# Redrawing a two-part transformer kernel: 64-column pieces in short tiles, earlier first rows, one multiplication per head

**Profile.** How to read it: one execution, slowest core, us unless ns; L and a number is a source line. 1 busy time by engine, 2 the same in 40 slices (tenths; PEclk the granted TensorE clock), 3 DMA queues, 4 the chain that set the end, 5 groups by cost and what they waited for, 6 DMA issues and landing times. The chain is left out here.

```text
span 260.4 us, 8017 instructions; the slowest of 8 cores (256.9 to 260.4 us)
## 1 busy us (share of the span) xinstructions
PE 242.8 (93%) x2999; PEld 169.4 (65%) x2999; DVE 188.7 (72%) x469; ACT 149.5 (57%) x321; POOL 132.4 (51%) x151
## 2 busy tenths in 40 slices
PE   7798999999999999996899999999889999999792
PEld 7676664565656565784465867865667666785582
DVE  0778996989998979168699878566595989644241
ACT  1394317567577558701468579546578757934433
POOL 8201723576984666932578658407135558734010
PEclk9689957999999999999799999999999999999997
DMA  6996000000000000000021100010100010201000
GB/s 139 296 348 225 8 0 1 3 3 4 3 4 0 3 4 3 3 3 0 3 63 43 23 3 23 3 43 1 43 20 3 3 42 15 52 3 41 3 0 25
DMA packets 3902, 9.77 MB, mean 38 GB/s; under 512 B 647, under 2 KB 1451, under 8 KB 3610
## 3 DMA queue, kind: packets, MB, share of 16 engines
q1 hardware_dynamic: 3722, 8.94, 12.1%
q10 hardware_dynamic: 144, 0.33, 0.5%
HBM read 6.57 MB, written 0.30 MB: 26 GB/s over the span
## 5 line engine op out<-in xcount | busy, mean ns | idle before, releaser
L1044 ACT ACTIVATE second<-bank 128x464 f32<-128x464 f32 x80 | 39.8, 563 | 26.7 <-PE bank L686 23.1
L1543 POOL TENSOR_TENSOR third<-second 128x580 f32<-128x580 f32 x30 | 42.5, 1416 | 24.5 <-ACT second L1044 11.3
L1255 DVE TENSOR_REDUCE max_part<-bank 116x1 f32<-116x512 f32 x80 | 50.3, 681 | 4.9 <-PE bank L656 4.4
L1559 POOL TENSOR_TENSOR first<-first 128x512 f32<-128x512 f32 (+1 forms) x20 | 25.6, 1281 | 17.8 <-DVE first L1384 17.8
L685 PE MATMUL bank<-q,k 128*128 128x464 f16 (+1 forms) x128 | 32.1, 302 | 0.0
L686 PE MATMUL bank<-q,k 128*128 128x464 f16 (+1 forms) x128 | 32.0, 300 | 0.0
L801 PE MATMUL bank<-ffn,rows_hT 128*128 128x512 f32 (+1 forms) x60 | 31.4, 626 | 0.5 <-DVE rows_hT L1369 0.5
L1566 POOL TENSOR_TENSOR first<-first,local_rinv 128x512 f32<-128x512 f32 (+1 forms) x20 | 20.6, 1042 | 10.0 <-DVE local_rinv L1405 9.2
L1573 POOL TENSOR_TENSOR local_diag<-mask,local_neg_max 128x256 bf16<-128x256 bf16 (+1 forms) x20 | 12.5, 634 | 24.3 <-DVE local_neg_max L1410 24.2
L152 PE MATMUL bank<-ones 128*128 128x128 f32 x122 | 19.4, 323 | 1.1 <-DVE ones L1184 1.1
L685 PEld LDWEIGHTS bank<-q,k 128*128 128x128 f16 x128 | 13.1, 103 | 11.3 <-issue 5.1
(11 more groups left out here) (187 smaller groups left out, 515.6 us busy)
## 6 DMA issues: line engine op xcount, KB each, us to landing
ffn<-in_ffn SPq DMA_DIRECT2D x2, 1668.0 KB, 16.5
v_cross<-v_own SPq DMA_DIRECT2D x18, 130.0 KB, 2.3
mla_vo<-in_mla_vo SPq DMA_DIRECT2D x1, 644.0 KB, 8.4
first<-in_rope SPq DMA_DIRECT2D x1, 640.0 KB, 17.4
early<-in_early ACTq DMA_DIRECT2D x1, 321.5 KB, 6.7
x<-in_x_own SPq DMA_DIRECT2D x1, 320.0 KB, 6.5
first<-in_mla_qk SPq DMA_DIRECT2D x1, 260.0 KB, 7.2
wmod<-in_wmod SPq DMA_DIRECT2D x1, 256.0 KB, 7.5
```

What stands on the lines that cost most here:

```text
L1044: act.activation(out, of, ACT.Exp).then_inc(bank.free, 1)
L1255: dve.tensor_reduce(max_part[0:T, u % 2, t, j:j + 1], bank.data[0:T, :], AX.X, ALU.max, negate=True).then_inc(bank.free, 1)
L1543: pool.tensor_tensor(sums[:, SLOT[u, n], :], before, probs[:, part[k + 1], :], ALU.add).then_inc(sum_step, 1)
L1559: pool.tensor_tensor(both, both, flat(rot_sin[0:t.w, t.two, i]), ALU.add).then_inc(added[i], 1)
```

**Starting point.**

| what | before |
|---|---|
| median of three runs | 261.75 us |
| profiled execution, time / span of the slowest core | 262.26 / 260.4 us |
| spans of all cores | 256.9 to 260.4 us |
| mean granted clock, all cores | 0.952 to 0.974 of full speed |
| busy: TensorE, VectorE, ScalarE, GpSimd | 242.8, 188.7, 149.5, 132.4 us |
| 60 to 100 us (global attention): TensorE, VectorE busy | 39.95, 36.52 of 40 us |
| 131 to 160 us (first local layer): TensorE, VectorE busy | 28.67, 26.87 of 29 us |
| 160 to 200 us: TensorE, VectorE busy | 38.26, 26.04 of 40 us |
| 200 to 230 us: TensorE, VectorE busy | 28.96, 25.59 of 30 us |
| 245 to 261 us (end): TensorE busy | 9.05 of 16 us |

**Reference program.**

```python
mod = (_silu(L0_c) @ L0_wmod).reshape(L0_c.shape[0], 6, 1, -1)
sa, ca, ga, sb, cb, gb = (mod[:, 0], mod[:, 1], mod[:, 2], mod[:, 3], mod[:, 4], mod[:, 5])
h = _layernorm(x, axis=-1) * (1 + ca) + sa
x = x + ga * attention(h)            # 8 heads over 1024 keys, latent (32 + 32 columns), softmax
h = _layernorm(x, axis=-1) * (1 + cb) + sb
for l in range(2):                   # two local layers
    s = shift_token(h)
    q, k, v = split(s @ wqkv[l])     # 8 heads of 64; q, k normalised, scaled, rotated
    o = local_attention(q, k, v)     # windows of 64 queries over 128 keys, masked softmax
    h = h + o @ wo[l]
    t = layernorm(shift_token(h)) * lg[l] + lb[l]
    a, g = split(t @ w1[l] + b1[l])
    h = h + (a * gelu(g)) @ w2[l] + b2[l]
x = x + gb * h
```

**Patch.** Four things change together. In short tiles the second block of queries takes 64 columns instead of 4 in the maxima, the maxima's shift and the weighing of values. For the heads 0 to 6 the result is multiplied by the inverse sums in one instruction on 128 partitions, and four transfers put its quarters into `o_stack`. The layer norm behind the attention is computed for tile 0 ahead of the others, as `centre` and `norm` on VectorE; GpSimd's part in it is dropped. Warm-up products move (4 before the first transposes and 8 before `absorb_q` become 11 and none), and all planned times and banks are new.

```diff
+        self.whole = [slice(c * WIN, (c + 1) * WIN) for c in range(BLOCKS)]
...
+LAST_PARTS = (range(0, 1), range(1, NTL - 1), range(NTL - 1, NTL))
+SETTLE = (range(0, 1), range(1, NTL))
+parts_of = lambda stack: LAST_PARTS if stack + 1 == H // STACK else PARTS
...
                 if j == 0:
-                    keep_warm(pe, g, bank.data, 4)
+                    keep_warm(pe, g, bank.data, 11)
...
-                pe.wait_ge(early_in, 16)
-                keep_warm(pe, g, bank.data, 8)
                 pe.wait_ge(mla_qk_in, 16)
...
+                for n in range(2):
+                    pe.wait_ge(o_moved[n], 64 * len(range(n, min((stack + 1) * STACK, H - 1), 2)))
-                for n, t in enumerate(PARTS[i]):
+                for n, t in enumerate(parts_of(stack)[i]):
...
-                    for c, b in enumerate(t.blocks):      # maxima
+                    for c, b in enumerate(t.whole):
...
-                for c, b in enumerate(t.blocks):          # shift
+                for c, b in enumerate(t.whole):
...
-                    for c, b in enumerate(t.blocks):      # weigh
+                    for c, b in enumerate(t.whole):
...
+                if u < H - 1:                             # share_out
+                    wait(dve, o_moved[u % 2], 64 * (u // 2))
+                    div = dve.tensor_tensor(o_quads[:, u % 2, :], bank.data[:, o_part], inverse[:, :], ALU.mult).then_inc(bank.free, 1)
+                    return
...
+            def statistics(k):
+                for i in ((0,), (1, 2))[k]:
+                    use["output", LAST_STACK, i].wait_read(dve)
+                for t in SETTLE[k]:
+                    dve.bn_stats(stats2[0:WIDTHS[t], t, :], g.x[0:WIDTHS[t], t, :]).then_inc(stat2_done, 1)
...
+            def centre(t):
+                w = WIDTHS[t]
+                dve.wait_ge(stat2_done, 2 * SETTLE[min(t, 1)].stop)
+                dve.scalar_tensor_tensor(out=g.r[0:w, t, :], in0=g.x[0:w, t, :], scalar=g.mv2[0:w, t, 0:1], in1=g.mod[0:w, 2, :],
+                                         op0=ALU.subtract, op1=ALU.mult).then_inc(centred, 1)
+
             def norm(t):
-                dve.wait_ge(rstd_step2, 3)
-                dve.tensor_scalar(row, g.x[0:w, t, :], g.mv2[0:w, t, 0:1], g.rstd2[0:w, t:t + 1], ALU.subtract, ALU.mult).then_inc(normed, 1)
-                if t == 0:
-                    dve.wait_ge(normed, 1)
-                    dve.tensor_tensor(row, row, g.mod[0:w, 2, :], ALU.mult).then_inc(r_step, 1)
-                    dve.wait_ge(r_step, 1)
-                    dve.tensor_tensor(row, row, g.mod[0:w, 1, :], ALU.add).then_inc(rows_ready, 1)
+                dve.wait_ge(rstd_step2, 3 * min(t, 1) + 3)
+                dve.wait_ge(centred, t + 1)
+                dve.scalar_tensor_tensor(out=row, in0=row, scalar=g.rstd2[0:w, t:t + 1], in1=g.mod[0:w, 1, :], op0=ALU.mult, op1=ALU.add).then_inc(rows_ready, 1)
...
-            def modulate(t):
...
+            def stack_up(u):
+                use["values_of", u].wait_read(sp)
+                for j in range(4):
+                    sp.dma_start(o_stack[u % STACK * DC:(u % STACK + 1) * DC, u // STACK, j * QQ:(j + 1) * QQ],
+                                 o_quads[DC * j:DC * (j + 1), u % 2, :]).then_inc(o_moved[u % 2], 16)
```

More of the change, by code:

```diff
@@ L182 @@
[L182 to L211, removed]
@@ L295 @@
[L295 to L300 removed]
+    wq_rope=(11.70,),
@@ new lines @@
+    wq_rope_low=(12.97,),
+    absorb_q=(9.71,),
+    wq_hi=(14.28,),
+    wq_low=(15.47,),
+    k_three=(19.51,),
+    silu_cb=(19.11,),
+    rows_out=(25.87,),
+    values=(18.62,),
+    values_out=(20.92,),
+    absorb_out=(22.46,),
+    bias_add=(28.32,),
+    gains=(34.84,),
+    gate_output=(64.06,),
+    gate_down=(81.45,),
+    stats=(7.25, 11.50),
+    root=(9.21, 12.85),
+    newton1=(9.78, 13.75),
+    down_q=(14.18, 14.67),
+    cq_hi=(15.28, 15.66),
+    cq_low=(16.27, 16.69),
+    down_k=(15.16, 17.76),
@@ new lines @@
+    k_hi=(16.24, 18.93),
+    k_low=(17.11, 20.24),
+    k_two=(16.98, 19.67),
+    mod_rows=(24.42, 25.04),
+    gate=(41.67, 44.32),
+    absorb=(21.38, 21.81),
+    bias=(22.89, 26.01),
+    shift=(35.73, 39.60),
+    shift_add=(39.11, 44.12),
+    gain_up=(86.17, 88.97),
+    statistics=(109.24, 111.34),
+    roots=(109.70, 112.63),
+    deviations=(110.31, 113.23),
+    xn=(10.47, 10.73, 10.98, 11.24, 12.72, 14.44, 14.70, 14.96, 15.21),
+    turn1=(11.69, 13.17, 16.03),
+    modulate1=(13.29, 13.97, 16.88),
@@ new lines @@
+    rope=(41.02, 42.87, 62.21, 93.13),
+    query=(17.36, 17.30, 17.56, 22.60, 28.29, 27.06, 43.82, 44.02, 53.06, 50.05, 61.88, 58.24, 67.40, 78.63, 75.83, 84.53),
+    query_hi=(17.83, 17.57, 18.38, 26.37, 29.15, 28.90, 45.15, 46.15, 53.48, 50.32, 62.56, 58.51, 69.07, 78.90, 76.71, 84.80),
+    query_lo=(18.53, 17.98, 19.32, 28.09, 31.17, 30.34, 46.77, 47.96, 54.22, 51.97, 64.37, 59.73, 70.00, 82.76, 78.43, 85.20),
+    join=(27.40, 39.02, 44.23, 56.10, 64.28, 76.06, 85.43, 90.54),
+    rows=(27.68, 39.34, 49.79, 58.29, 66.74, 76.43, 86.68, 91.07),
@@ new lines @@
+    place=(28.16, 39.81, 50.57, 59.22, 68.33, 77.26, 87.16, 91.55),
+    invert=(48.80, 57.77, 67.48, 73.42, 88.20, 97.65, 103.29, 106.01),
+    share=(49.89, 58.86, 69.74, 74.51, 90.63, 98.75, 104.38, 107.11),
+    stack_up=(50.28, 59.25, 70.13, 74.90, 91.02, 99.14, 104.77),
+    pair=(20.57, 20.82, 23.99, 21.08, 22.29, 27.99, 31.59, 25.71, 28.65, 34.91, 35.17, 39.03, 38.78, 35.42, 31.84, 49.23, 46.06, 51.93,
+          49.48, 54.11, 59.89, 56.34, 60.14, 59.63, 56.09, 64.84, 73.25, 67.65, 64.59, 69.97, 70.22, 80.47, 73.50, 76.74, 80.72, 80.98,
+          86.12, 85.03, 78.32, 86.38),
@@ new lines @@
+    output=(92.13, 94.61, 108.48, 108.70, 109.36),
+    add_output=(93.23, 95.05, 108.91, 109.58, 110.87),
+    centre=(110.05, 112.71, 112.97, 113.79, 124.67),
+    norm=(111.08, 114.05, 114.31, 124.41, 125.53),
+    load=(111.48, 114.71, 125.93, 153.50, 176.01, 193.67),
+    load_out=(111.81, 115.38, 126.32, 153.94, 176.44, 193.95),
+    load_shift=(112.50, 115.24, 126.40, 153.94, 176.75, 194.08),
+    q=(112.90, 115.87, 116.74, 126.87, 133.07, 154.60, 159.16, 177.88, 182.11, 194.49),
+    k=(113.77, 117.61, 118.50, 128.40, 140.06, 155.47, 162.07, 178.75, 182.98, 197.50),
@@ new lines @@
+    v=(114.93, 119.38, 120.27, 135.64, 144.89, 162.96, 166.03, 179.63, 188.36, 203.37),
+    q_out=(113.99, 116.96, 119.71, 130.39, 142.42, 156.10, 161.08, 179.93, 183.20, 195.98),
+    k_out=(114.88, 118.72, 126.55, 130.89, 142.92, 156.59, 163.18, 180.92, 184.19, 198.95),
+    v_out=(119.21, 120.49, 124.15, 137.68, 157.09, 164.07, 167.14, 186.24, 190.21, 210.33),
+    rot_q=(116.19, 122.47, 127.89, 136.16, 145.17, 159.52, 168.92, 181.18, 191.19, 200.72),
+    rot_k=(117.71, 121.15, 129.21, 137.48, 146.49, 166.09, 170.23, 182.50, 196.38, 202.04),
@@ new lines @@
+    sum_q=(114.64, 119.65, 125.79, 131.94, 143.35, 158.31, 163.07, 180.58, 186.99, 199.51),
+    sum_k=(115.58, 120.25, 127.28, 133.71, 143.96, 158.92, 164.87, 183.82, 188.69, 203.36),
+    floor=(117.51, 120.95, 131.74, 135.41, 144.97, 162.53, 171.55, 185.42, 189.39, 204.40),
+    rnorm=(117.84, 121.29, 132.07, 138.18, 151.57, 164.57, 172.14, 185.76, 189.73, 205.46),
+    newton=(119.03, 123.79, 133.09, 139.65, 154.28, 165.47, 173.62, 186.37, 192.51, 206.67),
+    add_q=(117.65, 123.93, 133.70, 137.62, 146.63, 165.02, 170.38, 186.97, 192.65, 202.18),
@@ new lines @@
+    add_k=(119.17, 122.61, 132.47, 138.94, 154.25, 167.55, 171.69, 183.96, 197.84, 204.30),
+    scale_q=(120.39, 125.25, 135.03, 140.41, 155.48, 166.35, 174.38, 188.30, 193.98, 207.43),
+    scale_k=(121.40, 126.26, 136.03, 144.09, 156.48, 168.88, 175.38, 189.30, 199.17, 208.43),
+    qT=(121.50, 126.36, 136.97, 142.07, 157.56, 172.39, 176.23, 190.89, 196.48, 209.58),
+    kT=(122.50, 127.74, 139.24, 148.52, 160.03, 172.83, 176.67, 193.73, 202.50, 210.42),
+    qT_low=(122.16, 127.05, 138.66, 150.57, 158.02, 173.05, 180.43, 192.54, 197.14, 210.04),
@@ new lines @@
+    kT_low=(123.16, 128.40, 140.56, 149.57, 160.49, 173.55, 181.42, 194.99, 203.46, 210.88),
+    qT_out=(122.66, 127.54, 139.16, 151.07, 158.31, 174.71, 181.92, 193.04, 197.64, 213.53),
+    kT_out=(123.66, 128.89, 141.06, 150.07, 160.78, 174.05, 182.42, 195.49, 204.96, 213.82),
+    maxima=(123.87, 129.55, 141.46, 151.62, 161.24, 175.39, 184.14, 195.87, 204.31, 211.76),
+    score=(124.43, 130.12, 143.14, 152.18, 164.35, 180.57, 184.70, 198.43, 206.42, 214.70),
+    oT=(135.20, 136.53, 153.73, 158.72, 169.11, 190.45, 191.39, 211.27, 212.37, 219.40),
@@ new lines @@
+    oT_out=(135.85, 137.18, 155.10, 159.38, 170.00, 191.10, 192.05, 211.93, 213.03, 219.93),
+    proj=(137.41, 138.33, 157.80, 160.27, 170.50, 191.83, 192.75, 212.81, 213.74, 220.43),
+    x_out=(138.80, 139.44, 160.84, 161.39, 171.75, 193.34, 193.87, 213.93, 214.85, 221.55),
+    move=(119.86, 121.86, 125.26, 138.33, 157.74, 164.72, 167.79, 186.89, 190.86, 210.98),
```

(164 more changed lines are left out.)

126 lines of the change are left out of this document (12 added, 114 removed), and 30 rows, old and new, of tables (exps, reduce, scores, values_of).

**Estimate beforehand.** The prediction took TensorE to bound the local layers and to be the fuller engine in the attention. Terms of 6.5, 1.5, 1.5 and 0.5 us sum to 10: 261.75 - 10 = 251.75, say 252.0 us, range 247.0 to 257.5.

**Effect.** The edit saved 3.3% of the run time.

The changed kernel takes 252.94 us (median of four runs, 252.41 to 254.81) beside 261.9 us for the kernel before on the same chip. The ratio is 0.9674, with a 95% interval of 0.962 to 0.9728: 9.0 us less by the medians, 8.5 us (7.1 to 10.0) by the ratio. The forecast was 252.0 us, 247.0 to 257.5. The profiled execution took 254.81 us; its slowest core, core 0, spans 253.0 us, the other seven 248.0 to 251.7.

A forecast was written before the change was run, and what follows sets the result against it.

The forecast's parts named there:

- The short tiles save 6.5 us: Local layers' short tiles: 64 columns save 1.0 and 2.6 us each, less 0.2 for the shift; 6.5 us counted for two.
- The way from the attention to the local layers saves 2.5 us, of which 1.5 stay: Behind the attention: settling tile 0 alone takes about 2.5 us off the chain; 1.5 us kept, later loads waiting as before or longer.
- The attention keeps 1.5 us: Attention: one division instead of four frees 0.95 us a head on VectorE, 6.7 us for seven; 1.5 us kept.
- The clock gives back 0.5 us, up to 4: Stretch at 1.2 GHz from 36 to 42 us: filling it returns up to 4 us, or the fall moves; 0.5 us counted.
- The new order may leave new gaps in front of dense work: Slower case: saved 10 us lost to waits, second 8 us stretch at 1.2 GHz costs 4 us; near 266 us, chance 0.05.
- the three terms beside the short tiles: Predicted savings: 1.5 us behind the attention, 1.5 us in the attention, 0.5 us from the clock.

**Why the prediction was right, and where it was not.**

The main cause of the gain (9.0 us by the medians, 8.5 by the ratio) is the 64-column piece in the short tiles. Given alone to the kernel before, it brought 7.65 us (254.45 beside 262.1 us; 8.0 us by the ratio); taken alone out of the changed kernel, it left 261.01 beside 262.1 us, 1.0 us of gain. In a short tile of 68 rows products on 64 and on 4 stationary columns took turns, and each change of width cost about 0.12 us and kept the two from running side by side: 3.7 us for the 32 products of the weighing, where equal widths take 1.12. It is the change and not the narrowness: with 32 columns instead of 4 the kernel took 262.98 us beside 262.03, and with the 4-column products kept but issued in blocks it took 257.82.

The total was right, but of the terms behind it one failed and two were off in size; that the errors nearly cancelled was luck. Step by step:

- *The short tiles save 6.5 us, because 4-column products run one after another where 64-column pairs overlap.* The size was low: alone they save 7.65 to 8.0 us. The prediction left out the four mask products ahead of the maxima, which took 0.64 us beside a 4-column block and take 0.24 with equal widths, 0.8 us for two tiles; and it rounded the rest down, though the saving came through whole. The mechanism was right in part: the missing overlap is 2.30 - 1.12 = 1.2 us of a weighing. The other 1.4 us are the changes of width, which the prediction did not name: they went away when the same 4-column products were issued in blocks.
- *The way from the attention to the local layers saves 2.5 us, of which 1.5 stay.* The record agrees with it, without proving the size: with the layer norm's statistics and deviations taken for all tiles at once again, the local layers start 2.0 us later and the time is 255.23 us beside 262.1, 1.5 us more than the changed kernel by the ratios and 0.9 us by the last `down` product, neither clear of noise.
- *The attention keeps 1.5 us, since TensorE is the fuller engine.* This step failed as a term of the sum. One division a head is worth even more inside the new order: with four put back the time was 255.52 us beside 262.1, 1.9 us more by the ratios, and TensorE was busy for 37.83 instead of 40.00 us from 60 to 100. But the attention as a whole ends no sooner than before (last `output` product at 114.7 to 116.4 us in three executions of the same attention, for 115.2, medians of the cores). In the old order TensorE was busy for 39.95 of these 40 us with four divisions, so there was next to nothing to win there. The sum gave the new order no cost of its own, nor the transfers: on the slowest core `output` waits 0.56 us for them at the end of the attention.
- *The clock gives back 0.5 us, up to 4, or falls in denser work.* It gave back next to nothing and moved. Over the eight cores the clock from 33 to 42 us rose from 0.50 to 0.69 before to 0.85 to 1.00 after, and from 42 to 50 us it fell from 0.99 to 1.00 to 0.57 to 0.79; over 28 to 54 us the median is 0.87 in both. Two of the eight cores stood at 0.80 there before, and one at 0.93 after.
- *The new order may leave new gaps in front of dense work, and a second stretch at 1.2 GHz.* The prediction named this as its strongest way to a slower kernel, with a chance of 0.05 for a slower time. It came in part. In the first local layer TensorE is idle for 5 of 29 us instead of 0.3, among them 2.67 us until the late norm of tiles 3 and 4, and every core then runs some 3.4 us at 1.2 GHz, a stretch that stood behind the attention before. What it cost was not measured by itself. It was made up later: at its first `down` product the changed kernel is 3.2 us behind the one with 64 columns alone, at its last 1.1 us ahead (medians of the cores).

So the three terms beside the short tiles, 3.5 us in the sum, came to 1.0 us (0.3 to 1.7) where the 64-column pieces were undone, and to 9.0 - 7.65 = 1.3 us by the medians, 0.5 us by the ratios, where these were given alone. The low term and the high ones nearly cancelled, and the forecast of 252.0 us stood 0.9 us from 252.94. Where the missing 2 us went is only partly shown: the attention, the gap and the clock behind it are seen, but no run moved the norm of tiles 3 and 4 or took the planned times, the banks and the warm-up products apart, so their share is a remainder and not a measurement.
